# Expert-mixing FFN on one core: load order of A, place of the additions, four PSUM bank pairs, and the split of the last rows

## The chip, the cores and the metric

One core of one Trainium2 chip. The metric is the device time of one execution in microseconds (us); smaller is better. TensorE does the products, VectorE (DVE) and ScalarE (ACT) the copies and the elementwise work, GpSimd (POOL) small staging copies, SyncE (SP) issues most DMAs.

## What is computed

```python
def _L0_cond_ref(x, A, B, adapter_ids):
    B_sel = B[adapter_ids]                              # 8 batches, rank 16
    A_sel = A[adapter_ids]
    Bx = jnp.einsum('bni,bri->bnr', x, B_sel)
    return jnp.einsum('bnr,bor->bno', Bx, A_sel)

def _L0_ffn_ref(x, gate_w, expert_w):                   # 8 experts, top 2
    gate_logits = jnp.einsum('bsh,he->bse', x, gate_w)
    top_vals, top_idx = jax.lax.top_k(gate_logits, 2)
    probs = jax.nn.softmax(top_vals, axis=-1)
    w_e = jnp.einsum('bsk,bske->bse', probs, jax.nn.one_hot(top_idx, 8))
    expert_out = jnp.einsum('bsh,eho->bseo', x, expert_w)
    return jnp.einsum('bseo,bse->bso', expert_out, w_e)

x = x + _L0_ffn_ref(_L0_cond_ref(x, A, B, ids), gate_w, expert_w)
```

x is 8 x 256 x 1024, the expert weights W are 8 x 1024 x 1024, all fp32. The input of the experts has rank 16 per batch, so the kernel multiplies A (1024 x 128, all adapters side by side) into W once and never forms the 1024-wide input.

## The kernel before, in words

**16 steps.** A step is one expert for one half (block) of the 1024 output columns: step 0 to 7 are the experts for block 0, step 8 to 15 for block 1. `experts_product` multiplies the eight K-chunks of A_T (128 x 128 each) with eight chunks of W (128 x 512) into one of four PSUM banks ps_P[:, step % 4]. W arrives in halves of 1 MB on SyncE's DMA queue, into eight slots; a load past the eighth waits until TensorE has used its slot (`W_used`). In step 0, W is cut into five pieces (`W_first`), and A arrives in three pieces on ScalarE's queue (`A_landed`: chunk 0, chunk 1, chunks 2 to 7). VectorE also makes a second A_T with neighbouring adapters swapped, for odd steps. After step 0, `gate_product` makes A x gate.

**Evacuation.** Two steps make a pair. ScalarE copies the rows of the odd adapters and VectorE those of the even ones from ps_P to M_sb: first `whole` (32 rows, four copies, j = 0 to 3), after the odd step of the pair, then `first_half` (16 rows, four copies), which overwrite the wrong upper rows. Both wait for each other's `whole` (`odd_rows`, `even_rows`, one count per group of four). TensorE waits for the counts before it reuses the banks two steps later.

**Routing.** For batch b = 0 to 7, in the steps 3 to 11: `BxT_product`, ScalarE's copy, `Bx_transposes`, VectorE's `route` (15 small operations: the top two of eight logits, softmax, and the outer product G), `g_transposes`, and ScalarE's copy of G transposed into GT.

**Finals.** `final(v)`, v = 0 to 15, is batch v % 8 for block v // 8: four matmuls 128 x 256 of M_now (the adapter's M_sb rows, staged by ScalarE's `stage_M(v)`) with GT, into two banks (FB = 2), two matmuls a bank. `add(v)` on VectorE adds each bank to x_keep (128 x 512), and a DMA stores the 512 KB: blocks 0 from ScalarE's queue, blocks 1 from SyncE's, the last one in two pieces of 256 KB. final(0) to final(4) (EARLY = 5) run after the steps 10 to 14, all in the bank pair ps_X; final(5) to final(15) run after step 15 and alternate ps_B and ps_X. M_now has two buffers: stage_M(v) waits for final(v - 2). final(8) and later need every row of block 1 in M_sb: `act.wait_ge(odd_rows, STEPS)` and the same for even_rows stand ahead of stage_M(8).

**Order.** Each engine's program is written by hand. VectorE's loop runs for each step: `route`, then the evacuation of two steps back, then `add`. After the loop VectorE evacuates one whole, one odd first half and two even first halves of the last pair, and ScalarE the rest, with three stage_M in between.

Of the kernel before, what the change touches and what calls it, by code (L numbers as in the profile page):

```python
# [5 lines left out]
P = 128  # L6
# [4 lines left out]
ALU = mybir.AluOpType  # L11
# [3 lines left out]
DMA = 16  # L15
# [5 lines left out]
FIRST_FINAL = 10  # L21
EARLY = 5


def adaln_ffn(nc, x_dram, ids, A_dram, B_rows, B_cols, gate_dram, W_dram, out_dram):
# [19 lines left out]
    with ExitStack() as ctx:  # L45
# [26 lines left out]
        M_sb = sb("M_sb", [P, BLOCKS * NA, N])  # L72
        M_now = [sb(f"M_now{q}", [P, N]) for q in range(2)]

# [19 lines left out]

        A_landed = [sem(f"A_landed{n}") for n in range(3)]
        B_landed = sem("B_landed")
# [25 lines left out]
        even_rows = sem("even_rows")  # L122
        last_wholes = sem("last_wholes")
        F_done = sem("F_done")
# [15 lines left out]
        def F_banks(v):  # L140
            return ps_X if v < EARLY or (v - EARLY) % 2 else ps_B

# [13 lines left out]
        def _(sp):  # L156
# [7 lines left out]
            def load_W_part(n, step, half, begin, end):  # L164
                sp.dma_start(W_sb[2 * step + half][:, begin:end, :],
                             W_dram[0, step, :, half * HALF + begin:half * HALF + end, :]).then_inc(W_first[n], DMA)

            load_W_part(0, 0, 0, 0, 1)
# [15 lines left out]
            for v in range(NB, 2 * NB):  # L184
                b = v - NB
                if b < NB - 1:
                    sp.wait_ge(F_added, v * FB + FB)
                    store(sp, b, 1)
                else:
                    for g in range(FB):  # L190
                        sp.wait_ge(F_added, v * FB + g + 1)
                        store(sp, b, 1, g * CF, CF)
            sp.wait_ge(stored[0], NB * DMA)
            sp.wait_ge(stored[1], (NB - 1 + FB) * DMA)

# [35 lines left out]
        def _(act):  # L231
            act.dma_start(A_T[0][:, 0:1, :], A_dram[:, 0:1, :]).then_inc(A_landed[0], DMA)
            act.dma_start(A_T[0][:, 1:2, :], A_dram[:, 1:2, :]).then_inc(A_landed[1], DMA)
            act.dma_start(A_T[0][:, 2:, :], A_dram[:, 2:, :]).then_inc(A_landed[2], DMA)
            act.dma_start(gate_sb[:], gate_dram).then_inc(gate_landed, DMA)
# [28 lines left out]
            def stage_M(v):  # L264
                b, blk = v % NB, v // NB
                a = act.value_load(ids_sb[0:1, b:b + 1], min_val=0, max_val=NA - 1)  # L266
                if v >= 2:
                    act.wait_ge(F_done, (v - 1) * FB)
                nc.scalar.copy(M_now[v % 2][:], M_sb[:, bass.ds(a + blk * NA, 1), :].rearrange("p b n -> p (b n)")  # L269
                               ).then_inc(M_staged, 1)  # L270
# [36 lines left out]
            for j in range(1, PAIRS):  # L307
                first_half(nc.scalar.copy, pair, j, 1)
            stage_M(EARLY + 2)
            act.wait_ge(last_wholes, PAIRS - 1)  # L310
            for j in range(2, PAIRS):
                last = first_half(nc.scalar.copy, pair, j, 0)
# [3 lines left out]
            for v in range(NB, 2 * NB):  # L316
                stage_M(v)
                if EARLY <= v - 3 < NB:
                    act.wait_ge(F_added, (v - 2) * FB)
                    store(act, v - 3, 0)  # L320

        @block.vector
        def _(dve):
# [5 lines left out]

            for n in range(3):  # L330
                dve.wait_ge(A_landed[n], DMA)
# [81 lines left out]
            def even_adapters_after(step):  # L413
                if step >= 1:
                    even_adapters((step - 1) // 2, whole if step % 2 else first_half)

            def add(v):
                b, blk = v % NB, v // NB
                for g in range(FB):
                    dve.wait_ge(F_done, v * FB + g + 1)  # L420
                    at = blk * CB + g * CF
                    kept = x_keep[:, b, at:at + CF, :].rearrange("p c t -> p (c t)")
                    nc.vector.tensor_tensor(kept, kept, F_banks(v)[g][:], ALU.add).then_inc(F_added, 1)  # L423

            for step in range(STEPS):
                b = x_after(step - 1)
                if b is not None:
                    route(b)
                even_adapters_after(step - 1)
                v = final_after(step - 1)  # L430
                if v is not None:
                    add(v)

            last_pair = STEPS // 2 - 1
            dve.wait_ge(W_used, 2 * STEPS)
            whole(nc.vector.tensor_copy, last_pair, 0, 0).then_inc(even_rows, 1)
            dve.wait_ge(odd_rows, 2 * last_pair + 1)
            first_half(nc.vector.tensor_copy, last_pair, 0, 1)
            dve.wait_ge(last_wholes, 1)
            dve.wait_ge(even_rows, 2 * last_pair + 1)  # L440
            for j in range(2):
                last = first_half(nc.vector.tensor_copy, last_pair, j, 0)
            last.then_inc(even_rows, 1)
            for v in range(EARLY, 2 * NB):
                add(v)

        @block.tensor
        def _(pe):
            def experts_product(step, begin, end):
                n = step % BANKS  # L450
                for kk in range(begin, end):
                    half, k = kk // HALF, kk % HALF
                    slot, use = (2 * step + half) % SLOTS, (2 * step + half) // SLOTS
                    if step == 0:
                        if kk <= 2:
                            pe.wait_ge(A_landed[kk], DMA)
# [41 lines left out]
            def final(v):  # L498
# [3 lines left out]
                if v == EARLY:  # L502
                    pe.wait_ge(GT_copied, NB)
                for g in range(FB):
                    if 1 <= v < EARLY:
                        pe.wait_ge(F_added, (v - 1) * FB + g + 1)
                    elif v > EARLY:
                        pe.wait_ge(F_added, (v - 2) * FB + g + 1)
                    for c in range(CF):
                        cc = g * CF + c  # L510
                        last = nc.tensor.matmul(banks[g][:, c * S:(c + 1) * S], M_now[v % 2][:, cc * P:(cc + 1) * P],  # L511
                                                GT[:, b, :], start=True, stop=True)
                    last.then_inc(F_done, 1)
# [79 lines left out]
```

## Time and profile before

| | us |
|---|---|
| median of 3 runs | 170.34 (170.28 to 170.63) |
| the profiled execution | 170.37 |
| its span in the trace | 168.6 |
| TensorE busy in the span | 159.2 |
| VectorE busy | 85.4 |
| ScalarE busy | 58.2 |

The span runs from the first to the last recorded event; the profiled execution took 1.77 us more than it. A row of the trace in order of time has its start, its length, the engine, the line, the operation, the output tile and inputs, and a count of instructions that follow one another; in square brackets stands how long the engine sat idle before it and what released it. An fp32 matmul shows as two records, so the eight products of a step are x16. "PEld" is TensorE's weight load, "SPq" and "ACTq" are the sequencers that issue DMAs. Engines' idle time costs nothing unless they are on the path that sets the end.

### The profile page before, as it was taken

To read this page: it belongs to the slowest core of one execution; us is meant where nothing else is said; L and a number is where in the kernel's file an instruction comes from. 1 tells how busy PE (TensorE), PEld (TensorE's weight loads), DVE (VectorE), ACT (ScalarE), POOL (GpSimd) and SP (SyncE) were. 2 spreads that over 40 slices of the span, in tenths; PEclk is the share of its full clock that TensorE was granted. 3 is DMA by queue.
4 is the path that set the end of the run, shared out by engine and by line. 5 is a ranking of instruction groups with operands and counts; after the bars stand their busy time and mean duration, and the time that the engine had idled before them with its cause. 6 is when DMAs were issued, how large, how long until landed. Compare 5 with 4: busy or idle time off the path is not lost.

```text
span 168.6 us, 1814 instructions
## 1 busy us (share of the span) xinstructions
PE 159.2 (94%) x586; PEld 84.9 (50%) x586; DVE 85.4 (51%) x243; ACT 58.2 (34%) x110; POOL 5.6 (3%) x30
## 2 busy tenths in 40 slices
PE   5799999999999999999999999799999999879991
PEld 5246444634444444444444464354646464658880
DVE  0030060061939393939393925996309630867773
ACT  1100000566070707060606262076006560873320
POOL 4000000101010101010100000000000000000000
PEclk9999999999999999999999999999999999999999
DMA  4999999999999999999999993883200311019876
GB/s 124 378 401 420 435 418 431 406 431 416 424 428 412 426 418 422 424 414 428 414 428 418 420 420 120 274 328 124 100 28 0 124 69 55 0 48 386 350 323 264
DMA packets 9657, 52.05 MB, mean 309 GB/s; under 512 B 1328, under 2 KB 1584, under 8 KB 4784
## 3 DMA queue, kind: packets, MB, share of 16 engines
q1 hardware_dynamic: 7776, 47.19, 69.0%
q10 hardware_dynamic: 1872, 4.76, 7.1%
q8 instruction: 4, 0.07, 0.2%
q14 instruction: 5, 0.04, 0.1%
HBM read 43.55 MB, written 8.39 MB: 308 GB/s over the span
## 4 chain that ended last, share of the span: by engine, by line
PE 85%; DMA 4%; DVE 4%; ACT 3%; issue 1%; ACTq 1%
PE ps_P L464 62%; PE ps_X L511 10%; PE ps_B L477 5%; PE ps_B L511 4%; DMA A_T<-A_dram 4%; DVE M_sb L138 2%; ACT M_sb L138 1%; ACT M_now L269 1%; PE ps_B L486 1%; PE ps_X L530 1%; PE ps_X L522 1%; PE ps_B L494 1%; DVE x_keep L423 1%; ACT M_sb L133 1%; ACTq L266 0%
## 5 line engine op out<-in xcount | busy, mean ns | idle before, releaser
L464 PE MATMUL ps_P<-W_sb,A_T 128*128 128x512 f32 x256 | 115.8, 601 | 1.5 <-DMA A_T<-A_dram 1.5
L464 PEld LDWEIGHTS ps_P<-W_sb,A_T 128*128 128x128 f32 x256 | 47.5, 192 | 56.1 <-issue 51.9
L133 DVE COPY M_sb<-ps_P 32x512 f32<-32x512 f32 x29 | 19.9, 686 | 19.5 <-PE ps_P L464 19.1
L133 ACT COPY M_sb<-ps_P 32x512 f32<-32x512 f32 x35 | 20.2, 576 | 17.1 <-PE ps_P L464 16.7
L138 DVE COPY M_sb<-ps_P 16x512 f32<-16x512 f32 x31 | 21.2, 685 | 9.1 <-ACT M_sb L133 8.7
L511 PE MATMUL ps_X<-GT,M_now 128*128 128x256 f32 x80 | 19.3, 384 | 2.5 <-ACT M_now L269 1.3
L138 ACT COPY M_sb<-ps_P 16x512 f32<-16x512 f32 x33 | 19.0, 576 | 2.8 <-DVE x_keep L423 2.4
L511 PEld LDWEIGHTS ps_X<-GT,M_now 128*128 128x128 f32 x80 | 14.9, 190 | 7.0 <-issue 3.0
L423 DVE TENSOR_TENSOR x_keep<-x_keep,ps_X 128x512 f32<-128x512 f32 x20 | 13.5, 686 | 7.5 <-PE ps_X L511 7.4
L367 DVE TENSOR_REDUCE Bx<-ps_B 128x48 f32<-128x192 f32 x8 | 2.9, 357 | 25.2 <-PE ps_B L486 25.2
L262 ACT COPY GT<-ps_B 128x256 f32<-128x256 f32 x8 | 3.0, 372 | 34.1 <-PE ps_B L494 28.8
L269 ACT COPY M_now<-M_sb 128x512 f32 x16 | 9.9, 618 | 9.1 <-PE ps_X L511 3.3
L511 PE MATMUL ps_B<-GT,M_now 128*128 128x256 f32 x48 | 11.4, 381 | 0.4 <-ACT M_now L269 0.4
L511 PEld LDWEIGHTS ps_B<-GT,M_now 128*128 128x128 f32 x48 | 9.0, 190 | 2.4 <-ACT M_now L269 0.8
L273 ACT COPY BG<-ps_X 128x512 f32<-128x512 f32 x1 | 0.6, 585 | 26.6 <-PE ps_X L530 26.6
L423 DVE TENSOR_TENSOR x_keep<-x_keep,ps_B 128x512 f32<-128x512 f32 x12 | 8.2, 686 | 2.5 <-PE ps_B L511 2.4
L477 PE MATMUL ps_B<-x_keep,BG_now 128*32 128x256 f32 x128 | 8.6, 385 | 0.0
L254 ACT COPY BxT<-ps_B 128x256 f32<-128x256 f32 x8 | 3.0, 372 | 8.0 <-PE ps_B L477 8.0
L335 DVE COPY A_T<-A_T 128x512 f32<-128x512 f32 x2 | 0.8, 424 | 8.6 <-DMA A_T<-A_dram 8.6
L477 PEld LDWEIGHTS ps_B<-x_keep,BG_now 128*32 128x32 f32 x128 | 3.3, 109 | 3.3 <-issue 1.9
L225 POOL COPY BG_now<-BT_sb 128x128 f32 x8 | 2.3, 293 | 75.9 <-PE ps_B L477 45.4
L486 PEld LDWEIGHTS ps_B<-ident,BxT 128*128 128x128 f32 x16 | 2.3, 141 | 4.2 <-issue 4.2
(42 smaller groups left out, 49.6 us busy)
## 6 DMA issues: line engine op xcount, KB each, us to landing
W_sb<-W_dram SPq DMA_DIRECT2D x30, 1024.0 KB, 18.8
x_keep<-x_dram SPq DMA_DIRECT2D x8, 1024.0 KB, 23.7
out_dram<-x_keep ACTq DMA_DIRECT2D x8, 512.0 KB, 2.6
out_dram<-x_keep SPq DMA_DIRECT2D x7, 512.0 KB, 2.8
W_sb<-W_dram SPq DMA_DIRECT2D x3, 512.0 KB, 7.5
W_sb<-W_dram SPq DMA_DIRECT2D x2, 256.0 KB, 3.8
B_sb<-B_rows_dram SPq DMA_DIRECT2D x1, 512.0 KB, 12.9
BT_sb<-B_cols_dram SPq DMA_DIRECT2D x1, 512.0 KB, 13.6
```

The costliest lines, as they stand in the source:

```text
L133: return copy(M_sb[Q * i:Q * i + Q, blk * NA + 2 * j + odd_adapter, :], ps_P[Q * j:Q * j + Q, n, :])
L138: return copy(M_sb[Q * i:Q * i + R, blk * NA + 2 * j + odd_adapter, :], ps_P[Q * j:Q * j + R, n, :])
L225: nc.gpsimd.tensor_copy(BG_now[q][:, :, 0:R], BT_sb[:, bass.ds(a, 1), :, :] .rearrange("p a c r -> p (a c) r")).then_inc(BG_staged, 1)
L254: nc.scalar.copy(BxT[:], ps_B[b % 2][:, 0:S]).then_inc(BxT_copied, 1)
L262: nc.scalar.copy(GT[:, b, :], ps_B[b % 2][:, 0:S]).then_inc(GT_copied, 1)
L269: nc.scalar.copy(M_now[v % 2][:], M_sb[:, bass.ds(a + blk * NA, 1), :].rearrange("p b n -> p (b n)")).then_inc(M_staged, 1)
L367: step(nc.vector.tensor_reduce(Bx[q][:], parts[:, :, 0:RG, :], mybir.AxisListType.X, ALU.add))
L423: nc.vector.tensor_tensor(kept, kept, F_banks(v)[g][:], ALU.add).then_inc(F_added, 1)
L464: ins = nc.tensor.matmul(ps_P[:, n, :], A_T[step % 2][:, kk, :], W_sb[slot][:, k, :], start=(kk == 0), stop=(kk == K - 1))
L477: part = nc.tensor.matmul(ps_B[q][n * Q:(n + 1) * Q, 0:S], BG_now[q][:, c, :], x_keep[:, b, c, :], start=(c < QUADS), stop=(c >= C - QUADS ...
L486: last = nc.tensor.transpose(ps_B[q][:, BX_AT + j * P:BX_AT + (j + 1) * P], BxT[:, j * P:(j + 1) * P], ident[:])
L511: last = nc.tensor.matmul(banks[g][:, c * S:(c + 1) * S], M_now[v % 2][:, cc * P:(cc + 1) * P], GT[:, b, :], start=True, stop=True)
```

## The change

Four edits.

1. **A's load.** The three pieces of A are cut as chunks 0-1, 2-3 and 4-7 and issued from SyncE, between the pieces of W: A01, W0, W1, A23, W23, A47, W45, W67. ScalarE's queue keeps the gate and the ids. In step 0 TensorE waits for a piece of A at chunks 0, 2 and 4.
2. **Additions first.** In VectorE's loop, `add` stands ahead of `route` and of the evacuation.
3. **Closing stage.** The finals from 5 on cycle over four bank pairs: ps_B, ps_X, ps_P 0-1, ps_P 2-3. M_now has four buffers, so that stage_M(5) to stage_M(7) stand together ahead of the last evacuation. final(7) waits for 14 counts of rows and final(8) for 16.
4. **Last pair and last store.** The last pair's twelve copies after the last step are split six (ScalarE, j = 2, 3) and six (VectorE, j = 0, 1), and no stage_M stands between them. The last bank of the last final is made in two banks, one matmul each, added in two pieces of 128 x 256 and stored in two pieces of 128 KB.

```diff
+M_BUFFERS = 4
+F_SETS = 4
+A_PARTS = ((0, 2), (2, 4), (4, 8))
...
         def F_banks(v):
-            return ps_X if v < EARLY or (v - EARLY) % 2 else ps_B
+            if v < EARLY:
+                return [ps_X[0][:], ps_X[1][:]]
+            return ([ps_B[0][:], ps_B[1][:]], [ps_X[0][:], ps_X[1][:]],
+                    [ps_P[:, 0, :], ps_P[:, 1, :]], [ps_P[:, 2, :], ps_P[:, 3, :]])[(v - EARLY) % F_SETS]
...
+            load_A_part(0)
             load_W_part(0, 0, 0, 0, 1)
             load_W_part(1, 0, 0, 1, 2)
+            load_A_part(1)
             load_W_part(2, 0, 0, 2, HALF)
+            load_A_part(2)
...
-            act.dma_start(A_T[0][:, 0:1, :], A_dram[:, 0:1, :]).then_inc(A_landed[0], DMA)
-            act.dma_start(A_T[0][:, 1:2, :], A_dram[:, 1:2, :]).then_inc(A_landed[1], DMA)
-            act.dma_start(A_T[0][:, 2:, :], A_dram[:, 2:, :]).then_inc(A_landed[2], DMA)
...
-            stage_M(EARLY)
+            for v in range(EARLY, NB):
+                stage_M(v)
             act.wait_ge(F_added, EARLY * FB)
             store(act, EARLY - 1, 0)
             act.wait_ge(W_used, 4 * pair + 4)
-            for j in range(1, PAIRS):
-                whole(nc.scalar.copy, pair, j, 0).then_inc(last_wholes, 1)
-            stage_M(EARLY + 1)
+            for j in range(PAIRS // 2, PAIRS):
+                last = whole(nc.scalar.copy, pair, j, 0)
+            last.then_inc(last_wholes[1], 1)
...
+            def add_last():
+                v = 2 * NB - 1
+                last_banks = (F_banks(v)[FB - 1], F_banks(v + 1)[0])
+                for g in range(FB - 1):
+                    add_bank(v, g)
+                for c in range(CF):
+                    dve.wait_ge(F_done, v * FB + FB + c)
+                    kept = x_keep[:, NB - 1, BLOCKS * CB - CF + c, :]
+                    nc.vector.tensor_tensor(kept, kept, last_banks[c][:, 0:S], ALU.add).then_inc(F_added, 1)
 
             for step in range(STEPS):
-                b = x_after(step - 1)
-                if b is not None:
-                    route(b)
-                even_adapters_after(step - 1)
                 v = final_after(step - 1)
                 if v is not None:
                     add(v)
+                b = x_after(step - 1)
+                if b is not None:
+                    route(b)
+                even_adapters_after(step - 1)
...
+                if v == EARLY + 2:
+                    pe.wait_ge(odd_rows, STEPS - 2)
+                    pe.wait_ge(even_rows, STEPS - 2)
+                elif v == EARLY + 3:
+                    pe.wait_ge(odd_rows, STEPS)
+                    pe.wait_ge(even_rows, STEPS)
                 for g in range(FB):
                     if 1 <= v < EARLY:
                         pe.wait_ge(F_added, (v - 1) * FB + g + 1)
-                    elif v > EARLY:
-                        pe.wait_ge(F_added, (v - 2) * FB + g + 1)
+                    elif v == EARLY + 1:
+                        pe.wait_ge(F_added, (EARLY - 1) * FB + g + 1)
+                    elif v >= EARLY + F_SETS:
+                        pe.wait_ge(F_added, (v - F_SETS) * FB + g + 1)
```

SyncE's queue from its start. W_sb 128x512 is one K-chunk (256 KB), 128x1024 two, 128x2048 a half step (1 MB); A_T 128x256 is two chunks of A. Before:

```order
L165 DMA W_sb<-W_dram 128x512 x2
L165 DMA W_sb<-W_dram 128x1024 x3
L161 DMA W_sb<-W_dram 128x2048 x2
L175 DMA B_sb<-B_rows_dram 128x1024
L176 DMA BT_sb<-B_cols_dram 128x1024
```

After:

```order
L176 DMA A_T<-A_dram 128x256
L171 DMA W_sb<-W_dram 128x512 x2
L176 DMA A_T<-A_dram 128x256
L171 DMA W_sb<-W_dram 128x1024
L176 DMA A_T<-A_dram 128x512
L171 DMA W_sb<-W_dram 128x1024 x2
L167 DMA W_sb<-W_dram 128x2048 x2
```

Three issues stand between the pieces of W's first step, and all later loads of SyncE come three issues later.

VectorE around step 11: Bx and G are the first and last operation of route(7), ps_X is the bank pair of final(0). Before:

```order
L397 TENSOR_TENSOR G<-Bx,w_e 128x128
L138 COPY M_sb<-ps_P 16x512 [waits odd_rows,even_rows]
L138 COPY M_sb<-ps_P 16x512 x3
L423 TENSOR_TENSOR x_keep<-x_keep,ps_X 128x512 [waits F_done] x2
L133 COPY M_sb<-ps_P 32x512 [waits W_used]
```

After:

```order
L136 COPY M_sb<-ps_P 32x512 [waits W_used]
L136 COPY M_sb<-ps_P 32x512 x3
L435 TENSOR_TENSOR x_keep<-x_keep,ps_X 128x512 [waits F_done] x2
L380 TENSOR_REDUCE Bx<-ps_B 128x48 [waits Bx_done]
L382 MEMSET total 128x2 [waits routed]
```

The two additions of final(0) moved from behind route(7) and four copies to ahead of both; those of the finals 1 to 4 moved ahead of the four copies of their step.

ScalarE behind the last step's product (the wait for W_used is the end of step 15). Before:

```order
L133 COPY M_sb<-ps_P 32x512 [waits W_used]
L133 COPY M_sb<-ps_P 32x512 x2
L266 TENSOR_LOAD ids_sb
L266 ISA x2
L269 ISA [waits F_done]
L269 COPY M_now0<-M_sb 128x512
L138 COPY M_sb<-ps_P 16x512 [waits odd_rows]
L138 COPY M_sb<-ps_P 16x512 x2
L266 TENSOR_LOAD ids_sb
L266 ISA x2
L269 ISA [waits F_done]
L269 COPY M_now1<-M_sb 128x512
```

After:

```order
L136 COPY M_sb<-ps_P 32x512 [waits W_used]
L136 COPY M_sb<-ps_P 32x512
L141 COPY M_sb<-ps_P 16x512 [waits odd_rows]
L141 COPY M_sb<-ps_P 16x512
L141 COPY M_sb<-ps_P 16x512 [waits last_wholes1]
L141 COPY M_sb<-ps_P 16x512
L279 TENSOR_LOAD ids_sb [waits even_rows,odd_rows]
L279 ISA x2
L282 ISA [waits F_done]
L282 COPY M_now0<-M_sb 128x512
```

Two stagings and two of ScalarE's eight copies are gone from between the end of step 15 and stage_M(8), the last four rows after.

## Rows read from the trace of the kernel before

**Rows 1.** The page: span, engines' shares, granted TensorE clock and DMA share in 40 slices.

```profile
span 168.6 us, 1814 instructions
PE 159.2 (94%) x586; PEld 84.9 (50%) x586; DVE 85.4 (51%) x243; ACT 58.2 (34%) x110; POOL 5.6 (3%) x30
...
PEclk9999999999999999999999999999999999999999
DMA  4999999999999999999999993883200311019876
```

**Rows 2.** The chain that ended last: start, length, what; its opening.

```profile
1.74 6.75 DMA A_T<-A_dram
...
15.64 13.84 PE ps_P L464 x32
```

**Rows 3.** Instructions in order of time, opening, SyncE and TensorE.

```profile
0.81 2.34 SPq L165 DMA_DIRECT2D W_sb<-W_dram  x5
...
4.25 2.07 PE L464 MATMUL ps_P<-W_sb,A_T 128*128 128x512 f32 x2 [0.16 <-DMA A_T<-A_dram]
...
8.54 5.42 PE L464 MATMUL ps_P<-W_sb,A_T 128*128 128x512 f32 x12 [1.33 <-DMA A_T<-A_dram]
```

**Rows 4.** DMAs issued near 1.8, 2.2, 2.7 and 5.65: KB, us to landing.

```profile
W_sb<-W_dram SPq DMA_DIRECT2D x1, 512.0 KB, 6.6
...
W_sb<-W_dram SPq DMA_DIRECT2D x1, 512.0 KB, 7.5
...
W_sb<-W_dram SPq DMA_DIRECT2D x1, 512.0 KB, 8.5
...
W_sb<-W_dram SPq DMA_DIRECT2D x1, 1024.0 KB, 15.6
```

**Rows 5.** Instructions in order of time around final(1), 98 to 111 us.

```profile
98.59 1.99 PE L511 MATMUL ps_X<-GT,M_now 128*128 128x256 f32 x8
...
102.55 0.36 DVE L367 TENSOR_REDUCE Bx<-ps_B 128x48 f32<-128x192 f32 x1 [4.57 <-PE ps_B L486]
...
105.44 2.77 DVE L138 COPY M_sb<-ps_P 16x512 f32<-16x512 f32 x4
...
107.50 0.38 PE L494 MATMUL ps_B<-ident,G 128*128 128x128 f32 x2
...
108.24 1.28 DVE L423 TENSOR_TENSOR x_keep<-x_keep,ps_X 128x512 f32<-128x512 f32 x2
...
109.08 1.97 PE L511 MATMUL ps_X<-GT,M_now 128*128 128x256 f32 x8 [1.19 <-DVE x_keep L423]
```

**Rows 6.** Instructions in order of time behind the last step, 143 to 152 us.

```profile
143.53 1.89 PE L511 MATMUL ps_B<-GT,M_now 128*128 128x256 f32 x8
...
143.73 0.68 DVE L133 COPY M_sb<-ps_P 32x512 f32<-32x512 f32 x1 [6.18 <-PE ps_P L464]
...
148.57 1.16 ACT L138 COPY M_sb<-ps_P 16x512 f32<-16x512 f32 x2
...
150.43 0.62 ACT L269 COPY M_now<-M_sb 128x512 f32 x1 [0.69 <-ACT M_sb L138]
...
151.10 1.99 PE L511 MATMUL ps_X<-GT,M_now 128*128 128x256 f32 x8 [0.50 <-ACT M_now L269]
```

**Rows 7.** The chain's finals; the last addition in order of time.

```profile
153.09 1.73 PE ps_B L511 x8
...
165.21 0.69 DVE L423 TENSOR_TENSOR x_keep<-x_keep,ps_B 128x512 f32<-128x512 f32 x1 [0.18 <-PE ps_B L511]
```

**Rows 8.** The page: ScalarE copies of 256 columns, of 512; count, busy, mean ns.

```profile
L133 ACT COPY M_sb<-ps_P 32x512 f32<-32x512 f32 x35 | 20.2, 576 | 17.1 <-PE ps_P L464 16.7
...
L262 ACT COPY GT<-ps_B 128x256 f32<-128x256 f32 x8 | 3.0, 372 | 34.1 <-PE ps_B L494 28.8
```

**Rows 9.** Stores: the last DMA issue; busy per engine, clock, DMA share, GB/s.

```profile
out_dram<-x_keep SPq DMA_DIRECT2D x1, 256.0 KB, 2.3
...
156.00:158.00 2.00, 2.00 (x11) 1.77 (x10) 1.65 (x3) 0.62 (x1) 0.00 (x0) 1.00 1.00 395
```

More of the change, by code:

```diff
@@ L72, in adaln_ffn @@
         M_sb = sb("M_sb", [P, BLOCKS * NA, N])
-        M_now = [sb(f"M_now{q}", [P, N]) for q in range(2)]
+        M_now = [sb(f"M_now{n}", [P, N]) for n in range(M_BUFFERS)]
         x_keep = sb("x_keep", [P, NB, C, S])
@@ L93, in adaln_ffn @@
         BX_AT = S
-        A_landed = [sem(f"A_landed{n}") for n in range(3)]
+        A_landed = [sem(f"A_landed{n}") for n in range(len(A_PARTS))]
         B_landed = sem("B_landed")
@@ L122, in adaln_ffn @@
         even_rows = sem("even_rows")
-        last_wholes = sem("last_wholes")
+        last_wholes = [sem(f"last_wholes{side}") for side in range(2)]
         F_done = sem("F_done")
@@ L189, in _ @@
                 else:
-                    for g in range(FB):
+                    for g in range(FB - 1):
                         sp.wait_ge(F_added, v * FB + g + 1)
                         store(sp, b, 1, g * CF, CF)
+                    for c in range(CF):
+                        sp.wait_ge(F_added, v * FB + FB + c)
+                        store(sp, b, 1, CB - CF + c, 1)
             sp.wait_ge(stored[0], NB * DMA)
-            sp.wait_ge(stored[1], (NB - 1 + FB) * DMA)
+            sp.wait_ge(stored[1], (NB - 1 + FB - 1 + CF) * DMA)
         @block.gpsimd
@@ L328, in table_step @@
                 ins.then_inc(tables, 1)
-            for n in range(3):
+            for n in range(len(A_PARTS)):
                 dve.wait_ge(A_landed[n], DMA)
@@ L415, in even_adapters_after, with add_bank @@
                     even_adapters((step - 1) // 2, whole if step % 2 else first_half)
+            def add_bank(v, g):
+                b, blk = v % NB, v // NB
+                dve.wait_ge(F_done, v * FB + g + 1)
+                at = blk * CB + g * CF
+                kept = x_keep[:, b, at:at + CF, :].rearrange("p c t -> p (c t)")
+                nc.vector.tensor_tensor(kept, kept, F_banks(v)[g], ALU.add).then_inc(F_added, 1)
             def add(v):
-                b, blk = v % NB, v // NB
                 for g in range(FB):
[L420 to L423, printed above, removed]
+                    add_bank(v, g)
+            def add_last():
+                v = 2 * NB - 1
+                last_banks = (F_banks(v)[FB - 1], F_banks(v + 1)[0])
+                for g in range(FB - 1):
+                    add_bank(v, g)
+                for c in range(CF):
+                    dve.wait_ge(F_done, v * FB + FB + c)
+                    kept = x_keep[:, NB - 1, BLOCKS * CB - CF + c, :]
+                    nc.vector.tensor_tensor(kept, kept, last_banks[c][:, 0:S], ALU.add).then_inc(F_added, 1)
             for step in range(STEPS):
+                v = final_after(step - 1)
+                if v is not None:
+                    add(v)
                 b = x_after(step - 1)
@@ L429, in _ @@
                 even_adapters_after(step - 1)
-                v = final_after(step - 1)
-                if v is not None:
-                    add(v)
             last_pair = STEPS // 2 - 1
             dve.wait_ge(W_used, 2 * STEPS)
-            whole(nc.vector.tensor_copy, last_pair, 0, 0).then_inc(even_rows, 1)
+            for j in range(PAIRS // 2):
+                last = whole(nc.vector.tensor_copy, last_pair, j, 0)
+            last.then_inc(last_wholes[0], 1)
             dve.wait_ge(odd_rows, 2 * last_pair + 1)
[L438 to L441, printed above, removed]
+            for j in range(PAIRS // 2):
+                first_half(nc.vector.tensor_copy, last_pair, j, 1)
+            dve.wait_ge(last_wholes[0], 1)
+            for j in range(PAIRS // 2):
                 last = first_half(nc.vector.tensor_copy, last_pair, j, 0)
-            last.then_inc(even_rows, 1)
-            for v in range(EARLY, 2 * NB):
+            last.then_inc(even_rows, 2)
+            for v in range(EARLY, 2 * NB - 1):
                 add(v)
+            add_last()
         @block.tensor
@@ L454, in experts_product @@
                     if step == 0:
+                        for part, (first, _) in enumerate(A_PARTS):
+                            if kk == first:
+                                pe.wait_ge(A_landed[part], DMA)
                         if kk <= 2:
-                            pe.wait_ge(A_landed[kk], DMA)
                             pe.wait_ge(W_first[kk], DMA)
@@ L506, in final @@
                         pe.wait_ge(F_added, (v - 1) * FB + g + 1)
[L507 to L508 removed]
+                    elif v == EARLY + 1:
+                        pe.wait_ge(F_added, (EARLY - 1) * FB + g + 1)
+                    elif v >= EARLY + F_SETS:
+                        pe.wait_ge(F_added, (v - F_SETS) * FB + g + 1)
                     for c in range(CF):
                         cc = g * CF + c
[L511 removed]
+                        out = banks[g][:, c * S:(c + 1) * S]
+                        if c and v == 2 * NB - 1 and g == FB - 1:
+                            last.then_inc(F_done, 1)
+                            pe.wait_ge(F_added, (v + 1 - F_SETS) * FB + 1)
+                            out = F_banks(v + 1)[0][:, 0:S]
+                        last = nc.tensor.matmul(out, M_now[v % M_BUFFERS][:, cc * P:(cc + 1) * P],
                                                 GT[:, b, :], start=True, stop=True)
```

22 lines of the change are left out of this document (12 added, 10 removed).

## The prediction

> **What bounds the kernel now.** I read the page first. TensorE is busy in 159.2 of 168.6 us and the DMA engines are full until about 100 us [rows 1], so there are two questions: where TensorE stands still, and whether the stream of weights leaves room for it to be earlier. The chain of waits answers the first. It is TensorE's from end to end except in four places. In the opening it waits for A's last piece, issued at 1.74 and landed at 8.49 [rows 2]; TensorE sat idle 1.33 us before it went on at 8.54 [rows 3]. In the middle final(1) starts at 109.08 after 1.19 us of idleness that VectorE's addition ended [rows 5]. Behind the last step TensorE has only finals, and final(8) starts at 151.10, when ScalarE has staged its M_now [rows 6]. From there the finals run 1.73 us each without a gap [rows 7], and last come one addition and one store. The four edits aim at one place each, so their gains add up, unless an earlier TensorE meets something that is late by itself.
>
> **Edit 1, A on W's queue.** SyncE's five pieces of W were issued 0.47 us apart from 0.81 on (2.34 / 5) [rows 3]. By the issue times and the times to landing [rows 4], chunks 2-3 of W (issued 1.75) landed at 8.35, chunks 4-5 (2.22) at 9.7, chunks 6-7 (2.69) at 11.2, and the first half of step 2 (5.6) at 21.2. In bytes: 2048 KB (A whole, and W to chunk 5) were there at 9.7, 2560 KB at 11.2, and 4096 KB more at 21.2, which is 410 KB per us. The new order moves the same bytes up to chunk 5 and up to chunk 7, so these keep 9.7 and 11.2 if the DMA engines are as full as before. What comes earlier is chunk 2: ahead of it now lie 1280 KB, 768 KB fewer than by 9.7, at 410 KB per us 1.9 us, so it is there at 7.8 instead of 8.5. A product (two matmul records) takes 13.84 / 16 = 0.865 us [rows 2]. Chunks 2-3 run from 7.8 to 9.5, chunks 4-5 from 9.7 to 11.4, chunks 6-7 from 11.4 to 13.2, where before chunk 7 ended at 13.96 [rows 3]: a gain of 0.8 us. It can be more, since A's first two pieces came in rows of 512 bytes and now come in rows of 1 KB, and the gate waits elsewhere. Its upper bound is set by the stream: step 2 was to start at 15.64 + 6.92 = 22.56 [rows 2] and its weights land at 21.2, so beyond 1.36 us TensorE waits there. Its lower bound: three issues now stand in between, and were it the issue that sets the landing, chunks 6-7 would land 3 x 0.47 = 1.4 us later, at 12.6, and step 0 would end at 14.35, a loss of 0.4. I take **1.0 us**, near the byte count and a little above it, because the opening's first transfers have the most to gain.
>
> The Trainium skill ("DMA: Bandwidth & Descriptors", section "Queues, rings and completion order") says that each DMA engine takes turns between the queue rows that have work, a packet at a time. This trace agrees in that A's last 384 KB took 6.75 us [rows 2], next to W's pieces; by that rule one queue loses no bandwidth against two, and the gain stays at 0.8 to 1.36.
>
> The gate and ids are issued 1.4 us earlier and TensorE needs the gate only after chunk 7. VectorE's swap of A needs A's last piece and has until step 1.
>
> **Edit 2, additions ahead of routing.** final(0) ends at 100.6 (98.59 + 1.99), but its additions wait until 108.24, behind route(7) and four copies [rows 5]. VectorE was idle for 4.57 us until 102.55, when route(7)'s input came [rows 5]. Two additions of 0.69 [rows 7], the second at 100.6, end at 101.3, and route(7) starts on time with 1.2 us to spare. final(1) then follows the transposes of G, which end at 107.88 (107.50 + 0.38), and gains the idle **1.19 us**. Late next are the four copies, which end at 108.21 (105.44 + 2.77) as before; step 12 waits for them, but comes after final(1), at 109.6. The other moved additions have the same form: the first halves of pair 5 now end 0.7 + 2.8 = 3.5 us after final(2), and step 14, which needs them, starts 6.9 + 1.73 = 8.6 us after it. ScalarE, which waits for VectorE's copies there, waits some 2 us longer and has 3 us or more in each step. So this edit's cost is nothing, with 5 us of cover.
>
> **Edit 3, bank pairs, and edit 4's even split.** The end of step 15 is at about 143.7. Before, between it and stage_M(8) ScalarE had eight copies and two stagings, its last copy ended at 149.73 (148.57 + 1.16), and stage_M(8) took a further 0.69 of sequencer work and 0.62 of copy [rows 6]. Now each of the two has six copies. VectorE is the slower: 6 x 0.69 (2.77 / 4 [rows 5]) from 143.73 gives 147.9; ScalarE at 0.58 (1.16 / 2 [rows 6]) gives 147.2. stage_M(8) follows at 147.9 + 0.69 + 0.62 = 149.2, and final(8) starts at 149.25 instead of 151.10: **1.85 us**. TensorE has the finals 5, 6 and 7 in between: from 143.53 [rows 6] three times 1.73 ends at 148.7, so it still waits 0.5 us. The bank pairs and the M_now buffers are what lets final(7) run before the additions: VectorE cannot add before 147.9.
>
> That is the added wait: six additions queue up. At 0.69 each they end at 152.0. final(9), 10 and 11 need the banks of 5, 6 and 7 at 151.2, 153.0 and 154.7; these are free at 149.3, 150.7 and 152.0. VectorE then takes 0.69 for every 0.865 that TensorE needs for a bank and has caught up after some eight banks, by final(12), three finals ahead of the end. The stores come closer, one per 1.38 us (two additions), 380 GB/s, against 395 GB/s with the DMA engines full [rows 9]: just enough.
>
> **Edit 4, the last store.** The last addition of 128 x 512 took 0.69, after 0.18 idle [rows 7]. Two of 128 x 256 are in no row. By ScalarE's copies, 0.372 against 0.576 [rows 8], one takes 0.69 x 0.65 = 0.45; two take 0.90 and start 0.18 earlier, so the last ends 0.03 later. The ends are 0.35 (half: 0.17 earlier) and 0.69 (no saving: 0.5 later). The last store is 128 KB instead of 256 KB, which took 2.3 us [rows 9]; at 395 GB/s 128 KB are 0.33 us, and the saving lies between nothing and that. I take 0.25, and for both **0.2 us**, between a loss of 0.5 and a gain of 0.5.
>
> The Trainium skill ("DMA: Bandwidth & Descriptors", section "Anatomy of one DMA") gives a transfer a fixed part of about 2 us beside its bytes and so speaks against small stores. Rows of 256 KB at 2.3 us agree with it; by that the halved store saves about 0.3, and the estimate for the sum would stay.
>
> **The sum.** 1.0 + 1.2 + 1.85 + 0.2 = 4.25 us off the profiled execution's 170.37 gives 166.1. The median, 170.34, is 0.03 lower and changes nothing. About 0.2% (0.35 us) is what a measurement of this kernel can tell from no change.
>
> **The rivals.**
> *A: the opening does not pay.* One queue issues a transfer each 0.47 us, and if that paces the first megabyte, edit 1 gives between 0 and -0.4: 167.1 to 167.5. For it: the DMA engines are only 40% busy in the first slice [rows 1]. Against it: the byte count.
> *B: it pays in full.* 1.36 in the opening and 0.5 at the end: 170.37 - 1.36 - 1.2 - 1.85 - 0.5 = 165.4.
> *C: VectorE becomes the bound of the closing.* If an addition behind a semaphore takes 0.865 instead of 0.69, its 22 additions from 147.9 end at 166.9 and not at 165.9 (165.21 + 0.69 [rows 7]): this stage loses 1.0 instead of gaining 2.05, 169.2. Against it: the idle 0.18 before the last addition is TensorE's pace, not VectorE's.
> *D, slower: TensorE's clock in the opening.* The first two matmuls took 2.07 us, the twelve from 8.54 took 0.45 each [rows 3], so TensorE began at the lower of its levels (1.2 GHz) and rose to 2.4 GHz during the first megabyte, though the granted clock is shown full in every slice [rows 1]. If the new rests (before chunk 0, and between chunks 1 and 2) keep it low through step 0, eight products take 1.73 from 4.4 on and step 0 ends at 18.2, 4.3 us later than before: 170.37 + 4.3 - 3.25 = 171.4. It decides from five slow products on. Against it: before, a rest of 1.33 us in this place cost no clock, and the new rest is shorter. The Trainium skill ("TensorE: Matmul & The Clock Gate", section "Part 1: The HAM clock gate") states that the array is slow by default, that sustained work frees it and that idleness takes it back; the trace agrees with the first half, and that one result of the rule is this rival.
>
> **How the numbers follow.** The forecast case (0.7 to 1.2 us in the opening, the others within 0.3 us of the working) has 0.62: 165.8 to 166.8. A has 0.17, B 0.11, C 0.06, D 0.03, the rest 0.01 for no change. The range takes in A and B with the bounds of the tail: 165.2 to 167.8. Faster 0.96, same 0.01, slower 0.03.
>
> **What will show it.** In the new trace: chunk 2's matmul at 7.8 and the gate product at about 13 instead of 13.96; no idle of TensorE before final(1), and VectorE's first addition ahead of route(7); TensorE idle about 0.5 us before final(8), which starts near 149.2 less the 2.2 us gained earlier, 147.0; six additions back to back behind VectorE's sixth copy, and idle gaps in VectorE again by final(12). Wrong would be a wait for W in step 1 or 2, a gap before final(9) to final(12), or step 12 waiting for rows.

## The result, and the profile after

The changed kernel took 168.48 us (median of 4, 168.05 to 169.23) against 170.33 before: a ratio of 0.988, 95% interval 0.985 to 0.991. It is faster by 1.85 us, where 4.25 was forecast, and slower than the whole range of 165.2 to 167.8. Its executions spread over 1.2 us, those of the kernel before over 0.35. The profiled execution (169.23) is the slowest of the four.

The page of the changed kernel, as [rows 1]:

```profile
span 167.3 us, 1815 instructions
...
PE 160.1 (96%) x586; PEld 85.8 (51%) x586; DVE 86.4 (52%) x246; ACT 56.9 (34%) x108; POOL 5.6 (3%) x30
...
PEclk9999999999999999999999999999999999999999
DMA  4999999999999999999999996494030303009976
```

TensorE is busier than before although its work is the same. The chain's opening, as [rows 2], shows where:

```profile
1.25 4.36 DMA W_sb<-W_dram
...
5.74 9.99 PE ps_P L495 x16
15.74 1.68 PE ps_X L566 x16
17.42 13.84 PE ps_P L495 x32
```

Step 0 starts at 5.74 and then takes 9.99 us without a wait; step 1 and 2 take 6.92 each. Step 1 starts at 17.42 instead of 15.64 [rows 2], 1.78 us later. TensorE's weight loads in order of time tell why:

```profile
7.58 0.33 PEld L495 LDWEIGHTS ps_P<-W_sb,A_T 128*128 128x128 f32 x1 [0.52 <-issue]
...
11.00 0.33 PEld L495 LDWEIGHTS ps_P<-W_sb,A_T 128*128 128x128 f32 x1 [0.52 <-issue]
...
12.14 0.19 PEld L495 LDWEIGHTS ps_P<-W_sb,A_T 128*128 128x128 f32 x1 [0.24 <-issue]
12.57 0.19 PEld L495 LDWEIGHTS ps_P<-W_sb,A_T 128*128 128x128 f32 x1 [0.24 <-issue]
```

Until 11.3 us they come 0.855 us apart and take 0.33, afterwards 0.43 apart and 0.19: TensorE ran at 1.2 GHz for seven records and at 2.4 GHz after. The PEclk row shows full speed all the same. The trace's first record of the clock, at full speed, begins at 11.56 us, and the row shows the time ahead of it as full too; in this opening the spacing of the instructions is the evidence and the row is not.

The weights for these products were less late than the products. W's pieces for the chunks 0, 2-3, 4-5 and 6-7 were issued at 1.25, 2.66, 3.62 and 4.09; KB and us to landing:

```profile
W_sb<-W_dram SPq DMA_DIRECT2D x1, 256.0 KB, 4.4
...
W_sb<-W_dram SPq DMA_DIRECT2D x1, 512.0 KB, 5.4
...
W_sb<-W_dram SPq DMA_DIRECT2D x1, 512.0 KB, 6.4
...
W_sb<-W_dram SPq DMA_DIRECT2D x1, 512.0 KB, 7.2
```

So chunk 0 landed at 5.65 (before: 0.81 + 3.2 = 4.0), chunks 2-3 at 8.1, 4-5 at 10.0 and 6-7 at 11.3. The last record of step 0 started at 14.7, more than 3 us after the last of them.

The other places, as [rows 5], the middle:

```profile
102.40 0.69 DVE L435 TENSOR_TENSOR x_keep<-x_keep,ps_X 128x512 f32<-128x512 f32 x1 [0.18 <-PE ps_X L555]
...
104.34 0.36 DVE L380 TENSOR_REDUCE Bx<-ps_B 128x48 f32<-128x192 f32 x1 [1.25 <-PE ps_B L517]
...
109.29 0.38 PE L525 MATMUL ps_B<-ident,G 128*128 128x128 f32 x2
...
109.51 1.89 PE L555 MATMUL ps_X<-GT,M_now 128*128 128x256 f32 x8
```

The additions are done 1.25 us before route(7), and final(1) follows the transposes without idle time. And as [rows 6] and [rows 7], the closing:

```profile
147.34 1.89 PE L555 MATMUL ps_P<-GT,M_now 128*128 128x256 f32 x8
...
149.02 1.28 ACT L282 COPY M_now<-M_sb 128x512 f32 x2 [1.40 <-PE ps_P L555]
...
149.69 1.99 PE L555 MATMUL ps_P<-GT,M_now 128*128 128x256 f32 x8 [0.46 <-ACT M_now L282]
...
154.31 0.69 DVE L435 TENSOR_TENSOR x_keep<-x_keep,ps_X 128x512 f32<-128x512 f32 x1
155.17 0.69 DVE L435 TENSOR_TENSOR x_keep<-x_keep,ps_X 128x512 f32<-128x512 f32 x1 [0.17 <-PE ps_X L555]
...
161.88 1.89 PE L555 MATMUL ps_P<-GT,M_now 128*128 128x256 f32 x8
...
163.55 0.75 DVE L449 TENSOR_TENSOR x_keep<-x_keep,ps_P 128x256 f32<-128x256 f32 x2
```

final(8) waits 0.46 us and starts 5.63 us after step 15's end (149.69 - 144.06 in the chain), where it was 7.40 (151.10 - 143.70): 1.77 gained. VectorE has idle gaps again from 155 us on.

### The profile page after: what moved, and what is told of

The parts are those of the page before. It is cut to its first block, busy times and chain, and to the rows that moved or that the text cites. A ratio compares the mean times of both kernels' runs of the same rounds, so it can differ in the third digit from the quotient of the medians.

```text
span 167.3 us, 1815 instructions
## 1 busy us (share of the span) xinstructions
PE 160.1 (96%) x586; PEld 85.8 (51%) x586; DVE 86.4 (52%) x246; ACT 56.9 (34%) x108; POOL 5.6 (3%) x30
## 4 chain that ended last, share of the span: by engine, by line
PE 91%; DVE 3%; DMA 3%; issue 0%; ACT 0%; ACTq 0%; SPq 0%; DVEq 0%
PE ps_P L495 68%; PE ps_X L555 7%; PE ps_B L508 5%; PE ps_P L555 4%; DMA W_sb<-W_dram 3%; PE ps_B L555 2%; DVE M_sb L141 2%; PE ps_B L525 1%; PE ps_B L517 1%; PE ps_X L574 1%; PE ps_X L566 1%; DVE M_sb L136 1%; DVE x_keep L435 0%; ACT M_now L282 0%; ACTq L279 0%
## 5 line engine op out<-in xcount | busy, mean ns | idle before, releaser
L495 PE MATMUL ps_P<-W_sb,A_T 128*128 128x512 f32 x256 | 117.5, 608 | 1.6 <-DMA W_sb<-W_dram 1.6
L141 DVE COPY M_sb<-ps_P 16x512 f32<-16x512 f32 x32 | 22.0, 686 | 9.2 <-ACT M_sb L136 8.7
L435 DVE TENSOR_TENSOR x_keep<-x_keep,ps_X 128x512 f32<-128x512 f32 x16 | 10.9, 687 | 16.4 <-PE ps_X L555 16.4
L555 PE MATMUL ps_X<-GT,M_now 128*128 128x256 f32 x64 | 15.2, 381 | 0.0
L555 PEld LDWEIGHTS ps_X<-GT,M_now 128*128 128x128 f32 x64 | 12.0, 190 | 3.2 <-issue 1.8
L555 PE MATMUL ps_P<-GT,M_now 128*128 128x256 f32 x40 | 9.4, 382 | 0.5 <-ACT M_now L282 0.5
L555 PEld LDWEIGHTS ps_P<-GT,M_now 128*128 128x128 f32 x40 | 7.5, 190 | 1.8 <-ACT M_now L282 0.9
L435 DVE TENSOR_TENSOR x_keep<-x_keep,ps_P 128x512 f32<-128x512 f32 x9 | 5.9, 685 | 0.9 <-PE ps_P L555 0.9
L555 PE MATMUL ps_B<-GT,M_now 128*128 128x256 f32 x24 | 5.7, 379 | 0.0
L555 PEld LDWEIGHTS ps_B<-GT,M_now 128*128 128x128 f32 x24 | 4.6, 190 | 1.0 <-issue 0.5
## 6 DMA issues: line engine op xcount, KB each, us to landing
B_sb<-B_rows_dram SPq DMA_DIRECT2D x1, 512.0 KB, 11.7
```

The costliest lines, as they stand in the source:

```text
L141: return copy(M_sb[Q * i:Q * i + R, blk * NA + 2 * j + odd_adapter, :], ps_P[Q * j:Q * j + R, n, :])
L435: nc.vector.tensor_tensor(kept, kept, F_banks(v)[g], ALU.add).then_inc(F_added, 1)
L495: ins = nc.tensor.matmul(ps_P[:, n, :], A_T[step % 2][:, kk, :], W_sb[slot][:, k, :], start=(kk == 0), stop=(kk == K - 1))
L555: last = nc.tensor.matmul(out, M_now[v % M_BUFFERS][:, cc * P:(cc + 1) * P], GT[:, b, :], start=True, stop=True)
```

## The experiments

Times are medians; kernels of one group ran together. The kernel before took 170.48 beside the first four, 170.28 beside the next four, 170.41 and 170.31 beside the last two groups, so 0.2 us between kernels of different groups says nothing. "Rest" is the time that TensorE sat idle between its warm-up products and step 0's first product.

**Ten warm-up products in the changed kernel** (`WARM_UP = 10`).

> The changed kernel with ten warm-up products instead of five; nothing else. In the changed kernel step 0's matmul records came 0.855 us apart from 5.74 to 11.3 and 0.43 us apart after that, and TensorE had rested 1.65 us before 5.74. Theory 1 (the rest after the warm-up keeps the clock low): with the rest filled, TensorE is at the full rate from about 6 us on, the first product still waits for W until 5.7, and chunks 4-5 and 6-7 wait for W (10.0 and 11.35), so the gate product starts near 13.4 instead of 15.74 and the kernel takes about 166.2 us. Theory 2 (only the late first piece of W counts, the clock rises at a fixed time whatever TensorE did): the same as the changed kernel, 168.5. Theory 3 (A on W's queue slows the whole stream): 168 or more, with waits for W that grow.

167.56 us (167.26 to 167.65). TensorE in the opening:

```profile
1.59 4.64 PE L561 MATMUL ps_X<-ident 128*128 128x128 f32 x20 [1.59 <-POOL ident L216]
6.02 8.13 PE L495 MATMUL ps_P<-W_sb,A_T 128*128 128x512 f32 x16
13.99 1.85 PE L566 MATMUL ps_X<-gate_sb,A_T 128*128 128x8 f32 x16
```

With the rest filled, the clock was at the higher level from 7 us on, and the gate product came 1.6 us earlier (13.99, in the same view 15.57 in the changed kernel). The executions spread over 0.4 us instead of 1.2. The fixed-time rival falls. More than half of the expected gain stayed away (0.9 us came of 2.3): the clock was still low until 7 us, and TensorE then waited for W.

**The ids' load behind step 0's weights**, alone and with ten warm-up products:

```diff
-            act.dma_start(ids_sb[:], ids.rearrange(...)).then_inc(ids_landed, DMA)
...
             load_W_part(4, 0, 1, 2, HALF)
+            sp.dma_start(ids_sb[:], ids.rearrange(...)).then_inc(ids_landed, DMA)
```

> The changed kernel with the load of the ids (128 rows of 32 bytes, all read from the same 32 bytes) moved from ScalarE's queue, where it runs beside the first piece of W, to SyncE's queue behind the last piece of step 0. In the changed kernel the DMA engines moved only about 100 GB/s between 3 and 5 us, while the ids' packets ran, and 266 and 343 in the half microseconds before. Theory (the ids' packets hold up the stream): the hole is gone, the first piece of W lands near 4.2 instead of 5.65 and chunk 2 near 6.8, TensorE's rest is 0.2 us instead of 1.65, and its clock rises near 6 as before: gate product near 12.9, the kernel about 165.8. Rival (the slow start is W's own: first reads of a queue are slow): first piece at 5.5 as in the changed kernel, 168.5.

> Ten warm-up products and the ids behind step 0's weights. If the ids' packets are the hole, the clock is already saved by the earlier first piece, and this is no better than that alone (165.8), or up to 0.3 us worse, since ten warm-up products at the low rate last until about 6 us. If the ids are not the hole, this is like ten warm-up products alone (166.2).

167.98 us (167.1 to 168.73) and 167.69 (167.11 to 168.0). W's first piece landed 3.2 and 3.4 us after its issue instead of 4.4, so the ids do hold it up, and with the ids alone moved the rest fell from 1.65 to 0.53 us. Yet the records stayed 0.855 us apart until 10.9, and the time gained 0.5 us, which is not clear of noise: 0.984 (0.980 to 0.987) against 0.988 (0.985 to 0.991) of the kernel before. With ten warm-up products, moving the ids gained nothing (167.69 against 167.56). TensorE, ids alone moved:

```profile
4.62 4.07 PE L495 MATMUL ps_P<-W_sb,A_T 128*128 128x512 f32 x4 [0.53 <-DMA W_sb<-W_dram]
9.02 6.34 PE L495 MATMUL ps_P<-W_sb,A_T 128*128 128x512 f32 x12 [0.33 <-DMA W_sb<-W_dram]
```

The stretch from 3 to 5 us (last two columns: DMA share, GB/s), before, then changed, then with the ids moved:

```profile
3.00:5.00 2.00, 1.84 (x7) 1.30 (x6) 0.00 (x0) 1.28 (x1) 0.00 (x0) 1.00 0.90 259
```

```profile
3.00:5.00 2.00, 1.09 (x6) 0.80 (x4) 0.00 (x0) 0.03 (x1) 0.00 (x0) 1.00 0.62 100
```

```profile
3.00:5.00 2.00, 1.47 (x7) 1.21 (x6) 0.00 (x0) 0.00 (x0) 0.00 (x0) 1.00 0.79 217
5.00:7.00 2.00, 2.00 (x3) 0.47 (x3) 0.00 (x0) 0.00 (x0) 0.00 (x0) 1.00 0.92 292
7.00:9.00 2.00, 1.69 (x2) 0.13 (x2) 0.00 (x0) 0.00 (x0) 0.00 (x0) 1.00 1.06 343
```

From 5 to 9 us the rate was lower than in the changed kernel (364 and 415 GB/s in the same two stretches), and that took back what 3 to 5 us had gained. None of the ids' packets ran there: in the two traces their 128 packets of 32 bytes stand at 10.2 to 11.7 and at 10.0 to 12.0 us. And while they ran the rate did not fall: 425 and 439 GB/s from 10 to 11 and 11 to 12 us with the ids alone moved.

**A back on ScalarE's queue, in its old pieces; the other edits stay.**

> The changed kernel without its first edit: A in the pieces 0, 1 and 2-7 on ScalarE's queue ahead of gate and ids, as before. Theory (the opening alone turned a gain into a loss, the other edits pay what the traces show, 1.19 + 1.85 + about 0.3 us): 170.35 - 3.3 = 167.0, the gate product at 13.8 to 13.95, and no spread between executions above 0.3 us. Rival (the edits interact, and the other three pay less alone): 167.8 or more.

167.08 us (167.04 to 167.50): the other three edits together pay 3.4 us, 3.25 forecast. The rival of an interaction falls.

**The kernel before with the new load of A alone.**

> The kernel before with the first edit alone: A in the pieces 0-1, 2-3, 4-7 on SyncE's queue between W's pieces. Theory (this edit costs what the changed kernel lost against its version with A on ScalarE's queue, 168.48 - 167.08 = 1.4 us, by a slow clock in step 0): 171.7, spread over executions of 1 us, step 0's matmul records 0.855 us apart until after 9 us. Rival (the loss needs the other edits too): 169.3 to 170.5.

171.48 us, ratio 1.0064 (1.0046 to 1.0081): a loss of 1.2 us with nothing else changed. TensorE began at 5.76 after 1.67 us of rest, and its records were 0.855 us apart until 10.0. The spread was 0.3, not 1.

**The kernel before with two warm-up products instead of five** (`WARM_UP = 2`).

> The kernel before with two warm-up products instead of five: its DMAs and their order are untouched, only TensorE rests from about 2.6 to 4.25 us, 1.65 us as in the changed kernel, instead of 0.16. Theory (rest ahead of the first product keeps the clock low for much of step 0): step 0's records stay 0.855 us apart until 9 to 11 us, the gate product starts about 1 us later, 171.0 to 171.8 with a wide spread. Rival (the rest does nothing, the slow step 0 of the changed kernel comes with its DMA order): 170.4.

170.55 us, ratio 1.0023 (0.9997 to 1.0049); nine of ten executions between 170.13 and 171.12, one at 172.35. In the profiled one the last slow record started at 8.42 and the gate product 0.34 us later than before. So a rest of 1.61 us did keep the clock low here too, until 9.4 instead of 6.2, but in this order of loads most of it hides behind the wait for A: the price forecast was not paid. The rest costs time where slow products set the end of step 0, as in the changed kernel, and not where they have a wait for a load behind them.

**VectorE's additions behind routing again**, and **two bank pairs instead of four** (`F_SETS = 2`), both with A on ScalarE's queue.

> A on ScalarE's queue, all other edits, but VectorE's additions again behind routing and evacuation. Theory: TensorE idles 1.19 us before final(1) again, 167.08 + 1.2 = 168.3. Rival (the additions' new place is hidden by the 0.5 us wait at final(8) or costs elsewhere): 167.5 or less.

> A on ScalarE's queue, all other edits, but the closing finals alternate over two bank pairs (ps_B, ps_X) instead of four; four M_now buffers and the even split of the last pair stay. Theory (VectorE cannot add final(5) before its sixth copy, so final(7) and final(8) wait for the additions of 5 and 6): final(8) starts 1.1 us later, 168.2. Rival (the pairs only move the wait, since final(8) waits for M_now anyway): 167.1.

168.68 and 168.53 us against 167.08. The waits came back where they were expected, the first for the additions, the second also:

```profile
108.85 1.97 PE L555 MATMUL ps_X<-GT,M_now 128*128 128x256 f32 x8 [1.19 <-DVE x_keep L435]
```

```profile
146.98 1.97 PE L555 MATMUL ps_B<-GT,M_now 128*128 128x256 f32 x8 [1.64 <-DVE x_keep L435]
```

The additions' place is worth 1.6 us by the medians and 1.35 by the two traces (final(1) starts that much later relative to the transposes of G); the pairs 1.45 by the medians and 1.26 in the traces (final(8) at 148.78 instead of 147.52). The medians are of two groups and the less exact of the two.

**The tail in one piece**, with A on ScalarE's queue.

> A on ScalarE's queue, all other edits, but the last bank of the last final in one piece again: one addition of 128 x 512 and a store of 256 KB. From the start of the last final to the end of the span the kernel before took 168.6 - 163.29 = 5.3 us and the version with the halved tail 165.2 - 159.71 = 5.5 us. Theory (the halved tail costs: its last store of 128 KB takes 2.4 us as long as one of 256 KB, and it comes behind one more issue): 0.15 us faster than that version's 167.08, 166.9. Rival (as predicted, the halved tail gains 0.2 us): 167.3.

167.14 us (167.07 to 167.28), the same as 167.08. The halved tail is worth nothing either way that can be measured. This kernel's trace and that of the halved tail show why. Counted from the start of the last final, the last addition ended 0.2 us earlier in halves (2.4 us against 2.6), but its store was the third issue in a row on SyncE's queue and began 0.24 us after that addition, where the single one began 0.03 after it. And a store of 128 KB takes as long as one of 256 KB did [rows 9]; in the changed kernel:

```profile
out_dram<-x_keep SPq DMA_DIRECT2D x1, 256.0 KB, 2.5
out_dram<-x_keep SPq DMA_DIRECT2D x2, 128.0 KB, 2.4
```

**A in its new pieces, all on ScalarE's queue**, then **the last piece alone on SyncE's**, then a **four-piece version** of that with six warm-up products and one tail.

```diff
-            load_A_part(0)
...
-            load_A_part(1)
...
-            load_A_part(2)
...
+            for n in range(3):
+                begin, end = A_PARTS[n]
+                act.dma_start(A_T[0][:, begin:end, :], A_dram[:, begin:end, :]).then_inc(A_landed[n], DMA)
```

> The changed kernel with A in its new pieces (chunks 0-1, 2-3, 4-7), but issued from ScalarE's queue. It separates the queue from the sizes. Between 3 and 5 us the kernels with two loading queues moved 250 to 292 GB/s, those with A on SyncE's queue 100 to 105, and 205 to 217 with the ids moved away. Theory (one queue alone cannot feed the DMA engines in the opening): 240 to 290 GB/s here, no slow clock beyond about 7 us, 166.8 to 167.2. Rival (the sizes or the larger first piece do it): 100 to 220 GB/s and 168 or more.

> Chunks 0-1 and 2-3 of A from ScalarE's queue, chunks 4-7 from SyncE's behind W's chunks 2-3: both queues are fed, and nothing that is needed late stands beside what is needed early. Theory: chunk 2 can start near 7.6 instead of 8.15, chunk 4 waits for W until about 9.5, gate product at 13.0 to 13.3: 166.7. But the ids' packets now run from about 3.5 us on; if they hold up the stream as in the changed kernel, W's first pieces come late and the kernel takes 167.5 to 168.5.

> Chunks 0, 1 and 2-3 of A from ScalarE's queue, 4-7 from SyncE's behind W's chunks 2-3, six warm-up products instead of five, and the tail in one piece: meant as the best version. If the ids do no harm at 4 us: 166.4. If they hold up the stream: 167 to 168, with 100 to 200 GB/s between 3 and 5 us; the sixth warm-up product then keeps the clock from adding to it.

166.63, 168.17 and 166.89 us. The first differs from the changed kernel in A's queue alone and is 1.85 us faster; with A go the gate and the ids, whose issues now stand behind A's again. So the new pieces are good (167.08 with the old ones on the same queue; gate product at 12.94 instead of 13.41), and the move to SyncE's queue is what costs. It moved 259 GB/s from 3 to 5 us. The third took 166.89, between its two forecasts, with 251 and 223 GB/s from 8 to 9 us, among its ids' packets. The second lost the gain again, and not in those two microseconds (272 GB/s) but in those in which the ids' packets ran:

```profile
7.50:8.50 1.00, 1.00 (x4) 0.44 (x3) 0.14 (x1) 0.00 (x0) 0.00 (x0) 1.00 0.78 208
```

**The ids on SyncE's queue behind step 0's weights, with A on ScalarE's**; the same for **the last piece on SyncE's queue**; and the first **with six warm-up products**.

> A in its new pieces on ScalarE's queue, the ids on SyncE's queue behind step 0's weights. With the ids on ScalarE's queue the rate fell to about 280 GB/s from 10 to 10.5 us, when step 0 was already loaded. Theory (the ids' packets slow a stream that runs on the other queue, not their own): no dip at 10 us, but step 0 is as before, so the time is the same, 166.6. Rival (a queue without small packets is no faster): the dip stays.

> Chunks 0-3 of A on ScalarE's queue, chunks 4-7 and the ids on SyncE's. With the ids on ScalarE's queue this order took 168.17 us, with 186 to 230 GB/s between 7.5 and 8.5 us, while the ids' packets ran, and chunk 4 waiting for W until 10.81. Theory (ids): the dip is gone, chunk 4 starts before 9.8, 166.6 to 167.0. Rival (from 5 us on only SyncE's queue carries anything, and one queue is slow): dip stays, 167.8 or more.

> As e13, with six warm-up products instead of five, so that TensorE rests about 0.1 us instead of 0.34 ahead of its first product. Theory (the rest delays the clock's rise): full rate from about 5 to 6 us instead of 7.2; step 0 still waits for W, so 0.1 to 0.4 us faster than e13, with less spread. Rival: the same as e13.

166.66, 166.66 and 166.48 us. In the second the same stretch now reads

```profile
7.50:8.50 1.00, 1.00 (x3) 0.46 (x3) 0.55 (x2) 0.00 (x0) 0.00 (x0) 1.00 1.03 422
```

and the kernel gained 1.5 us by moving 4 KB. But the dip did not vanish: in all three it stands at 10 us (231, 231 and 230 GB/s from 10 to 10.5), where the ids now run on the weights' own queue. So the expectation that only a stream on the other queue suffers was wrong. In these kernels the dip stands where the ids' packets run and costs time only where TensorE waits for W; with A on SyncE's queue and the ids as late, above, they ran without one.

The first of these kernels also settles what A's queue costs without the ids. It differs from the changed kernel with the ids moved (167.98) in A's queue alone, with the gate's issue that goes with it, and is 1.3 us faster: 0.978 (0.975 to 0.980) against 0.984 (0.980 to 0.987) of the kernel before. Its rates from 5 to 9 us, against 292 and 343 there:

```profile
5.00:7.00 2.00, 2.00 (x3) 0.84 (x3) 0.00 (x0) 0.00 (x0) 0.00 (x0) 1.00 1.05 411
7.00:9.00 2.00, 2.00 (x4) 0.76 (x3) 0.76 (x2) 0.00 (x0) 0.00 (x0) 1.00 1.04 407
```

The sixth warm-up product brought the higher clock in from 5.1 us instead of 8.4 in the profiled executions, and 0.2 us by the medians, which the intervals cannot tell apart. This last version is the best: 166.48 us (166.38 to 166.87), ratio 0.978 (0.975 to 0.980).

## Why the prediction was wrong, point by point

**Edit 1 failed.** The forecast was a gain of 1.0 us; it was a loss of 1.2 alone and of 1.4 among the other edits. The step that failed is rival D's dismissal at 0.03, "the new rest is shorter". I never worked out when the first product starts. It started at 5.74, after a rest of 1.65 us in place of 0.16, and seven records, three and a half products, ran at the lower clock. D's mechanism was the right one at under half its price: it put eight slow products from 4.4 us on at 4.3 us, where three and a half from 5.74 on moved the end of step 0 by 1.8 us.

The byte count beside it nearly held. Chunks 2-3, 4-5 and 6-7 landed at 8.1, 10.0 and 11.3, where 7.8, 9.7 and 11.2 were worked out. An estimate: from these landings, at 0.865 us a product, the gate product starts at 13.5, and it started at 15.74. So about 0.3 us of the miss is the stream's and 2.2 the clock's. The late first piece counts only through the clock: at the full rate chunks 0 and 1 from 5.74 would end at 7.5, before chunk 2 is there. Ten warm-up products, which did not bring W sooner and were slow themselves, gave back 0.9 of the medians' 1.4.

**Why the first product came late.** The condition "if the DMA engines are as full as before" failed where it mattered: 100 GB/s instead of 259 from 3 to 5 us, and W's first piece at 5.65 instead of 4.0. I had noted that gate and ids are issued 1.4 us earlier and counted that as free. That the ids hold up this piece is shown: 4.2 to 4.4 us to landing in the three profiles with the ids beside it (the changed kernel, the one with ten warm-up products, and the first edit alone), 3.2 and 3.4 in the two with the ids moved. It is not the whole loss. Moving the ids alone gained 0.5 us, within the noise, and A on SyncE's queue cost 1.3 us with the ids out of the way. The gate's load moves up with A's change of queue too, and no run moves it alone, so its part in the 1.3 us is open. So is why the rate stayed at 292 to 343 GB/s from 5 to 9 us there, when the changed kernel had 364 and 415 on the same queue. The prediction also let "one queue loses no bandwidth against two" keep its lower bound at 0.8 us; these rows do not bear that out.

How the rest and the clock go together, over the profiles of all kernels: a rest of at most 0.2 us went with the full rate from 5.1 to 7.2 us on; one of 0.2 to 0.6 us with the full rate from 6.9 to 8.4, and once, with A on SyncE's queue and the ids moved, only from 10.9; one of 1.6 to 1.7 us with 9.4 to 11.6. So a longer rest goes with a later rise, but the rest alone does not fix the time.

**Edit 2 held**: 1.19 forecast, 1.35 in the traces; no step waited for rows.

**The closing held**: 1.85 forecast, 1.77 measured; TensorE's wait at final(8) was 0.46 where 0.5 was worked out, and VectorE's backlog delayed no final. Rival C did not occur. But "caught up after some eight banks, by final(12)" does not follow from the prediction's own rates: 2.8 us behind and 0.175 us gained a bank are sixteen banks, up to the last final. That VectorE did catch up, and by final(10), the sum had by luck: queued additions start 0.60 us apart, not 0.69. [rows 5] had shown it (two in 1.28 us), and the sum did not use it.

**The tail** was forecast at +0.2 and is nothing. The last addition ended 0.2 us earlier in halves, where 0.03 later was worked out, but the third issue in a row ate that, a term that the sum did not have, and the smaller store saved nothing. The Trainium skill ("DMA: Bandwidth & Descriptors", section "Anatomy of one DMA") gives a transfer that GpSimd issues a fixed part of about 2 us whatever its size. The rows here are of SyncE's queue, 2.4 for 128 KB and 2.3 to 2.5 for 256 KB; they agree with a fixed part of that order and show no saving.

The three edits that held were forecast at 3.25 us and pay 3.4; the whole miss is the opening.

## What to carry to other kernels

When a transfer changes its queue, list what moves up on the queue that it left: here a load of 4 KB that became one of the first delayed the first piece of weights by about 1 us. Work out when the first product starts, not only when the later ones can, and keep warm-up work running until then. Halving the last store from 256 to 128 KB gained nothing here: it landed no sooner and added an issue.

## What the runs showed of the hardware

While the 128 packets of 32 bytes from one address ran, the core's DMA rate was often low: 100 GB/s at 3 to 5 us (217 with the ids moved), 208 at 7.5 to 8.5 (422 with the ids moved), 230 and 231 at 10 to 10.5 in three kernels. But not always: with the ids on ScalarE's queue behind A, as in the kernel before, 10 to 10.5 us had from 279 to 468 in seven profiles, and in the two kernels with A on SyncE's queue and the ids behind it the rate did not fall at all (425 and 439 at 10 to 12 us in one). So the packets alone do not make the dip. A on ScalarE's queue beside W on SyncE's opened faster than both on SyncE's: 411 and 407 GB/s against 292 and 343 from 5 to 9 us, with the ids in the same place. And the granted clock was reported as 1.00 where the matmuls' spacing of 0.855 us, twice the 0.43 of later, shows 1.2 GHz: for the first microseconds of a kernel, read the spacing.
